# Graph attention with residual LayerNorm: one eviction for the transposed probabilities, an earlier preparation of x, epsilon's product from PSUM and the variance sum on GpSimd

## What was changed

There are four edits. The eight transposes of a tile signal once, and ScalarE takes all 1024 columns of the high part in one operation; VectorE's two low halves both wait for it. The two halves of x are prepared at steps -3 and 1 relative to the batch before instead of -1 and 2. Epsilon's product is formed for every tile right after its residual, with one factor from y and the other from the gather's PSUM tile (before: four tiles at once, both from y), and the next gather into that PSUM tile waits for this product instead of the residual. The sum of variance and epsilon's part for each four tiles moves from VectorE to GpSimd, ahead of the power.

```diff
--- before.py
+++ after.py
@@ -35,7 +35,7 @@
 Q = 4
 Y_SLOTS = 3 * Q
 PREP_FIRST = (0, 2)
-PREP = (-1, 2)
+PREP = (-3, 1)
 PE_MASKED = 0
 PLAIN = 3
 
@@ -185,6 +185,7 @@
         moments_ready = sem("moments_ready")
         eps_ready = sem("eps_ready")
         variance_ready = sem("variance_ready")
+        last_variance_ready = sem("last_variance_ready")
         std_ready = sem("std_ready")
         neg_mean_ready = sem("neg_mean_ready")
         shift_ready = sem("shift_ready")
@@ -532,7 +533,7 @@
             act.wait_ge(scores_ready, g + 1)
             if g >= ROW_SLOTS:
 
-                act.wait_ge(pT_ready, 2 * (g - ROW_SLOTS) + 2)
+                act.wait_ge(pT_ready, g - ROW_SLOTS + 1)
             act.activation(probs[:, g % ROW_SLOTS, :], neg_scores[:, g % ROW_SLOTS, :], ACT.Exp, bias=row_min[:, g:g + 1],
                            scale=-1.0).then_inc(probs_ready, 1)
 
@@ -547,25 +548,22 @@
 
                     pe.wait_ge(lo_ready, 2 * (g - 1) + j // Q + 1)
                 last = pe.transpose(ps_trans[:, j, :], probs[:, g % ROW_SLOTS, j * P:(j + 1) * P], ident[:, :])
-                if j % Q == Q - 1:
-                    last.then_inc(pT_ready, 1)
+            last.then_inc(pT_ready, 1)
 
         def split_high(act, g):
 
+            act.wait_ge(pT_ready, g + 1)
             if g >= 2:
 
                 act.wait_ge(pv_ready, g - 1)
+            act.activation(pT_hi[:, g % 2, :], ps_trans[:, :, :].rearrange("p t d -> p (t d)"), ACT.Copy,
+                           scale=P_SCALE).then_inc(hi_ready, 1)
+
+        def split_rest(dve, g):
+
+            dve.wait_ge(hi_ready, g + 1)
             for k in range(2):
                 half = slice(k * BANK, (k + 1) * BANK)
-                act.wait_ge(pT_ready, 2 * g + k + 1)
-                act.activation(pT_hi[:, g % 2, half], ps_trans[:, k * Q:(k + 1) * Q, :].rearrange("p t d -> p (t d)"),
-                               ACT.Copy, scale=P_SCALE).then_inc(hi_ready, 1)
-
-        def split_rest(dve, g):
-
-            for k in range(2):
-                half = slice(k * BANK, (k + 1) * BANK)
-                dve.wait_ge(hi_ready, 2 * g + k + 1)
                 dve.scalar_tensor_tensor(pT_lo[:, g % 2, half],
                                          ps_trans[:, k * Q:(k + 1) * Q, :].rearrange("p t d -> p (t d)"), P_SCALE,
                                          pT_hi[:, g % 2, half], op0=ALU.mult, op1=ALU.subtract).then_inc(lo_ready, 1)
@@ -611,10 +609,10 @@
                 pe.wait_ge(lo_ready, 2 * g + 2)
             if g >= G - 2:
 
-                pe.wait_ge(y_ready, g - 1)
+                pe.wait_ge(eps_ready, g - 1)
             elif g >= 1 and g != G - 3:
 
-                pe.wait_ge(y_ready, g)
+                pe.wait_ge(eps_ready, g)
             for j in range(T):
                 if g >= G - 2 and j % Q == 0:
 
@@ -647,24 +645,27 @@
             dve.wait_ge(stats_ready, g + 1)
             dve.bn_aggr(mean_var[:, g % Y_SLOTS, :], stats[:, g % Y_SLOTS, :]).then_inc(moments_ready, 1)
 
-        def eps_parts(dve, g, count):
+        def eps_parts(dve, g):
+
+            r = g % Y_SLOTS
+            dve.wait_ge(y_ready, g + 1)
+            dve.scalar_tensor_tensor(eps_part[:, r:r + 1], y[:, r, D:D + 1], EPS, gather_place(g)[:, D:D + 1],
+                                     op0=ALU.mult, op1=ALU.mult).then_inc(eps_ready, 1)
+
+        def variances(eng, g, count, signal):
 
             rows = slice(g % Y_SLOTS, g % Y_SLOTS + count)
-            dve.wait_ge(y_ready, g + count)
-            dve.scalar_tensor_tensor(eps_part[:, rows], y[:, rows, D], EPS, y[:, rows, D],
-                                     op0=ALU.mult, op1=ALU.mult).then_inc(eps_ready, 1)
-
-        def variances(dve, n, g, count):
+            eng.wait_ge(moments_ready, g + count)
+            eng.wait_ge(eps_ready, g + count)
+            eng.tensor_tensor(variance[:, g:g + count], mean_var[:, rows, 1], eps_part[:, rows], ALU.add).then_inc(signal, 1)
+
+        def inverse_std(pool, n, g, count):
 
             rows = slice(g % Y_SLOTS, g % Y_SLOTS + count)
-            dve.wait_ge(moments_ready, g + count)
-            dve.wait_ge(eps_ready, n + 1)
-            dve.tensor_tensor(variance[:, g:g + count], mean_var[:, rows, 1], eps_part[:, rows], ALU.add).then_inc(variance_ready, 1)
-
-        def inverse_std(pool, n, g, count):
-
-            rows = slice(g % Y_SLOTS, g % Y_SLOTS + count)
-            pool.wait_ge(variance_ready, n + 1)
+            if n < QUADS - 1:
+                pool.wait_ge(variance_ready, n + 1)
+            else:
+                pool.wait_ge(last_variance_ready, n - QUADS + 2)
             pool.tensor_tensor(std_inv[:, rows], variance[:, g:g + count], power[:, 0:count], ALU.pow).then_inc(std_ready, 1)
 
         def shifts(pool, n, g, count):
@@ -760,6 +761,7 @@
             make_mask(pool, 4)
             for g in range(G):
                 if g % Q == 2 and g >= Q:
+                    variances(pool, g - Q - 2, Q, variance_ready)
                     inverse_std(pool, g // Q - 1, g - Q - 2, Q)
                 if g % Q == 3 and g >= Q:
                     shifts(pool, g // Q - 1, g - Q - 3, Q)
@@ -892,32 +894,28 @@
                 if g >= 2:
                     moments(dve, g - 2)
                 if g in range(1, G - 1):
+                    eps_parts(dve, g - 1)
                     statistics(dve, g - 1)
-                if g % Q == 0 and g >= Q:
-                    eps_parts(dve, g - Q, Q)
-                if g % Q == 1 and g >= Q:
-                    variances(dve, g // Q - 1, g - Q - 1, Q)
                 if g + 2 < G - 1:
                     merge(dve, g + 2)
                 if g + 3 == G - 1:
                     merge(dve, g + 3)
-            eps_parts(dve, G - Q, 2)
-            variances(dve, QUADS - 1, G - Q, 2)
+            variances(dve, G - Q, 2, last_variance_ready)
             dve.tensor_scalar(faults[:, 3 * G:3 * G + 1], faults[:, 3 * G:3 * G + 1], A_LIMIT, None, ALU.is_ge)
             dve.tensor_scalar(faults[:, 0:G], row_min[:, :], MAX_LIMIT, None, ALU.is_ge)
             residual(dve, G - 2)
+            eps_parts(dve, G - 2)
             statistics(dve, G - 2)
-            eps_parts(dve, G - 2, 1)
             moments(dve, G - 2)
-            variances(dve, QUADS, G - 2, 1)
+            variances(dve, G - 2, 1, last_variance_ready)
             dve.tensor_scalar(faults[:, G:2 * G], row_min[:, :], -MAX_LIMIT, None, ALU.is_le)
             residual(dve, G - 1)
             statistics(dve, G - 1)
-            eps_parts(dve, G - 1, 1)
+            eps_parts(dve, G - 1)
             moments(dve, G - 1)
-            variances(dve, QUADS + 1, G - 1, 1)
+            variances(dve, G - 1, 1, last_variance_ready)
             normalise_last(dve, QUADS, G - 2)
-            dve.wait_ge(variance_ready, QUADS + 2)
+            dve.wait_ge(last_variance_ready, 3)
             dve.tensor_scalar(faults[:, 2 * G:3 * G], variance[:, :], VAR_LIMIT, -1.0, ALU.is_lt, ALU.mult).then_inc(faults_step, 1)
             normalise_last(dve, QUADS + 1, G - 1)
             dve.wait_ge(faults_step, 1)
```

## The program it belongs to

```
def _edge_scores(h, a_k):
    e = jnp.einsum('bid,bjd->bij', h * a_k[:, 0], h)
    return jax.nn.leaky_relu(e, negative_slope=0.2)
scores = jnp.where(adj == 1, _edge_scores(h, a_0), -9e15)      # ... adj == 2, 3, 4 with a_1, a_2, a_3
alpha = jax.nn.softmax(scores, axis=-1)
g = jnp.einsum('bij,bjd->bid', alpha, h)
out = layernorm(x + g)                                         # (v - mean) / sqrt(var + 1e-05)
```

## The kernel as it stood

| | |
|---|---|
| time, median of 3 runs | 254.48 us (254.41 to 256.03) |
| profiled execution: its time, its span | 254.55 us, 252.8 us |
| PE busy | 244.1 us (97%) |
| ACT busy | 236.1 us (93%) |
| DVE busy | 230.2 us (91%) |
| POOL busy | 219.2 us (87%) |
| granted TensorE clock, mean | 0.997 |
| ACT slope L514, 128x1024 from PSUM, x64 | 66.3 us, mean 1035 ns |
| DVE variance L662, x18 | 9.8 us, mean 545 ns |
| DVE epsilon L654, x18 | 8.8 us, mean 490 ns |
| idle before the PE weight loads of the transposes L549 | 16.3 us, of it 7.0 released by ACT's exponentials (14 times) |

### One profiled run, no edit

The page is one execution under the profiler, slowest core; times in us unless marked ns, Lnnn a source line. Parts: engine busy times, 40 slices in busy tenths (PEclk is TensorE's granted clock), DMA queues, the critical chain, the costliest instruction groups (busy, mean ns, idle before and its releaser), DMA issues.

```text
span 252.8 us, 6924 instructions
## 1 busy us (share of the span) xinstructions
PE 244.1 (97%) x2520; PEld 190.6 (75%) x2520; DVE 230.2 (91%) x528; ACT 236.1 (93%) x353; POOL 219.2 (87%) x190
## 2 busy tenths in 40 slices
PE   7899999999999999999999999999999999999982
PEld 3367887787788778778777877877787787778782
DVE  0669998999989999999989999899999999898986
ACT  3799988999999999999999999999999999999893
POOL 2849889899998999999898998989999898999723
PEclk9999999999999999999999999999999999999998
DMA  6999447946584955958378675957559454920104
GB/s 184 374 354 336 129 133 190 220 133 202 199 192 156 272 176 161 220 158 259 133 233 204 164 238 158 202 186 244 177 174 242 128 174 158 190 63 3 45 0 125
DMA packets 41713, 46.06 MB, mean 182 GB/s; under 512 B 16976, under 2 KB 33360, under 8 KB 41680
## 3 DMA queue, kind: packets, MB, share of 16 engines
q1 hardware_dynamic: 40864, 45.03, 62.4%
q10 hardware_dynamic: 816, 0.59, 0.7%
HBM read 37.75 MB, written 4.19 MB: 166 GB/s over the span
## 4 chain that ended last, share of the span: by engine, by line
PE 90%; ACT 3%; DVE 2%; DMA 2%; issue 1%; POOL 1%; POOLq 0%; SPq 0%; ACTq 0%; DVEq 0%
PE ps_edge L491 32%; PE ps_trans L549 22%; PE ps_out L626 11%; PE ps_out L623 11%; PE ps_out L625 11%; PE ps_prep L367 2%; DMA x_raw<-in_x 2%; DVE pT_lo L594 1%; ACT probs L536 1%; ACT sloped L514 1%; ACT pT_hi L561 1%; PE ps_out L780 1%; PE ps_edge L499 1%; DVE neg_scores L526 0%; POOL std_inv L668 0%
## 5 line engine op out<-in xcount | busy, mean ns | idle before, releaser
L472 POOL TENSOR_TENSOR sloped<-sloped,mask 128x1024 f32<-128x1024 f32 x60 | 128.0, 2134 | 15.4 <-ACT sloped L514 15.3
L491 PE MATMUL ps_edge<-hT 128*128 128x512 f16 x384 | 93.3, 379 | 0.8 <-DVE row_min L526 0.7
L623 PE MATMUL ps_out<-x_pair,pT_hi 128*128 128x129 f16 x496 | 87.1, 220 | 0.0
L626 PE MATMUL ps_out<-x_pair,pT_lo 128*128 128x129 f16 x496 | 87.1, 220 | 0.0
L625 PE MATMUL ps_out<-x_pair,pT_hi 128*128 128x128 f16 x496 | 87.0, 219 | 0.0
L569 DVE SCALAR_TENSOR_TENSOR pT_lo<-ps_trans,pT_hi 128x512 f16<-128x512 f32 x124 | 79.6, 683 | 7.8 <-ACT pT_hi L561 7.5
L526 DVE CUSTOM_DVE_ANT_0 neg_scores<-ps_edge,sloped 128x1024 f32<-128x1024 f32 x64 | 77.7, 1215 | 5.5 <-POOL sloped L472 3.4
L536 ACT ACTIVATE probs<-neg_scores,row_min 128x1024 f32<-128x1024 f32 x64 | 74.5, 1166 | 1.5
L514 ACT ACTIVATE sloped<-ps_edge 128x1024 f32<-128x1024 f32 x64 | 66.3, 1035 | 6.2 <-PE ps_edge L491 2.2
L549 PEld LDWEIGHTS ps_trans<-ident,probs 128*128 128x128 f32 x496 | 57.0, 141 | 16.3 <-ACT probs L536 7.0
L561 ACT ACTIVATE pT_hi<-ps_trans 128x512 f16<-128x512 f32 x124 | 68.0, 615 | 0.0
(11 more groups left out here) (65 smaller groups left out, 134.8 us busy)
## 6 DMA issues: line engine op xcount, KB each, us to landing
adj_in<-in_adj SPq DMA_DIRECT2D x63, 512.0 KB, 3.9
out<-y_out SPq DMA_DIRECT2D x15, 256.0 KB, 4.2
x_raw<-in_x SPq DMA_DIRECT2D x7, 512.0 KB, 5.4
x_raw<-in_x ACTq DMA_DIRECT2D x1, 256.0 KB, 3.6
x_raw<-in_x SPq DMA_DIRECT2D x1, 256.0 KB, 4.7
adj_in<-in_adj ACTq DMA_DIRECT2D x1, 256.0 KB, 4.5
adj_in<-in_adj SPq DMA_DIRECT2D x1, 256.0 KB, 5.8
x_pair<-hT SPq DMA_TRANSPOSE x14, 5.2
```

Source lines behind the costliest of these rows:

```text
L472: pool.tensor_tensor(sloped[:, g % 2, c:N], sloped[:, g % 2, c:N], mask[:, g % MASK_SLOTS, c:N], ALU.add).then_inc(masked_ready, 1)
L491: last = pe.matmul(z[:, c:c + BANK], hT[:, b % 2, kind, rows], hT[:, b % 2, m, c:c + BANK], start=start, stop=stop)
L623: pe.matmul(place[:, 0:D + 1], pT_hi[:, g % 2, pj], x_pair[:, b % 2, j, D:2 * D + 1], start=(j == 0), stop=False)
L626: last = pe.matmul(place[:, 0:D + 1], pT_lo[:, g % 2, pj], x_pair[:, b % 2, j, D:2 * D + 1], start=False, stop=(j == T - 1))
```

## A guess before measuring

TensorE was taken to bound the kernel, with about 3.3 us of waiting to win between steps 12 and 60; two thirds of it gave 254.5 - 2.2 = 252.3 us, range 250.6 to 255.2.

## Measured

Faster: a run takes 0.8% less time than it did.

The changed kernel took 253.41 us (median of 8 runs, shortest 252.70) against 254.68 us before (median of 8, shortest 254.41). The ratio, taken over the executions and not from the two medians (which give 0.995), is 0.992, 95% interval 0.989 to 0.9949. The shortest executions differ by 1.7 us and the two profiled ones by 1.85 us.

A forecast was written before the change was run, and what follows sets the result against it.

The forecast's parts named there:

- TensorE sets the pace, and only some 3.3 us of waiting in 48 steps can be won: Steps 12 to 60: TensorE's 48 steps and ten preparations fill 173.5 of 176.8 us, leaving about 3.3 us of waiting.
- The share of two thirds: Of the 3.3 us of TensorE waiting, two thirds was expected to go: 254.5 - 2.2 = 252.3 us.
- Start and tail hardly change: Outside the 48 steps from 60.09 to 236.87 us, the kernel's start and tail were expected to hardly change.
- The waits come from late exponentials or a late merge: TensorE's waits were placed at steps in which ScalarE's exponentials or VectorE's merge run late.
- One ScalarE operation instead of two is worth 0.05 to 0.2 us a step, as slack: ScalarE's two 615 ns halves become one operation like the 1035 ns slope, saving 0.05 to 0.2 us per step, only slack.
- The later low part costs 0.35 us, which VectorE's slack covers: The low part starts only after the whole high part, about 0.35 us later; VectorE's slack should cover it.
- A single-column product with a factor from PSUM takes about 0.15 us: On VectorE, four single-column epsilon products, estimated at 0.15 us each, replace one four-column product of 0.91 us.
- Preparations four steps apart spread ScalarE's extra work: Preparations four steps apart instead of three and five spread the extra ScalarE work evenly; no separate size given.
- GpSimd gets 0.3 us more per four steps: GpSimd gets about 0.3 us more per four steps, which brings it close to TensorE's pace.

## Review

### Why the prediction was right, and where its reasons were not

The change made the kernel 0.992 times as long (0.989 to 0.9949), 1.85 us between the two profiled executions, because TensorE waits less: from its first full step to its last edge products 4.3 us of waiting became 2.5 us, while its work per step stayed at 3.52 us. The saving comes from two edits acting together, the single ScalarE operation and the new epsilon and variance; with those two and the preparation left in place the kernel took 252.7 us, ratio 0.9907, no less a gain than the whole change.

- *TensorE sets the pace, and only some 3.3 us of waiting in 48 steps can be won.* Right, and it fixed the size: those 48 steps went from 176.78 to 174.67 us, of which 3.3 and 1.2 us are waiting. The forecast took two thirds of it, 2.2 us and 252.3 us; the runs gave 2.1 us there, and 253.41 us as median (shortest 252.70). The share of two thirds was not worked out from any step, so that it came this close is in part luck.
- *Start and tail hardly change.* Nearly: the steps ahead of those 48 lost 0.25 us, as the single ScalarE operation put 0.33 to 0.40 us of waiting into the second step of every kernel that has it, and none of the others waits there.
- *The waits come from late exponentials or a late merge.* Right, and the experiments separated them. Two steps after every preparation ScalarE was late, and TensorE lost 0.18 to 0.19 us as its transposes waited for the exponentials. Where a long epsilon product stood on VectorE behind a late start, the next edge products lost 0.2 us more waiting for the row minimum, which VectorE's merge of the scores gives.
- *One ScalarE operation instead of two is worth 0.05 to 0.2 us a step, as slack.* Right: 68.0 us became 63.4 us for 62 tiles, 0.07 us each. The wait behind a preparation fell from 0.19 to 0.06 us, about as much as two such steps save. Only this edit does that: without it, with the other two in place, 0.19 us stood in every fourth step and the waiting was 3.2 us.
- *The later low part costs 0.35 us, which VectorE's slack covers.* The size is right (in one and the same step the low part of the transposed probabilities began 0.38 us ahead of the edge products before and 0.06 us ahead with the ScalarE edit alone); the slack is there only in company. With the ScalarE edit alone the waiting rose from 4.3 to 5.6 us (0.8 us of it before a batch's first gather) and the ratio was 1.0034 (0.9999 to 1.0068): what the prompt exponentials gave was lost again behind the long epsilon product, where the row minimum came 0.25 us late. Beside the epsilon edit the same change took 1.0 us of waiting away (3.1 to 2.1 us).
- *A single-column product with a factor from PSUM takes about 0.15 us.* Right, 155 to 157 ns in all 62 cases, although nearly all of them ran wholly inside an operation of GpSimd. Before, four columns took 0.15 to 0.91 us; one from 91.45 to 92.36 us ended with GpSimd's mask operation (91.31 to 92.34). The same holds for the variance sum: in the four kernels that keep both on VectorE, all 86 of these operations that took over 0.25 us ended within 0.03 us of the end of a GpSimd operation. The Trainium skill, "SBUF — State Buffer", section "SBUF: two separate sides", says that a VectorE operation with two SBUF inputs and a GpSimd operation that reads SBUF exclude each other for a whole instruction; this trace agrees, with 0.91 us against 0.15 us. Width and operand changed together, so the runs do not say which of them freed the operation.
- *Preparations four steps apart spread ScalarE's extra work.* This step failed. Moved alone, the preparation left 0.19 us two steps behind each, in other steps; it won 1.4 us because in the steps with a long epsilon product VectorE's low part then began 0.53 us ahead of the edge products instead of 0.09, and the product took 0.47 us instead of 0.91, so that the row minimum was in time. Beside the epsilon edit, which removes that wait as well, it won nothing (3.1 us of waiting without it, 3.2 us with it).
- *GpSimd gets 0.3 us more per four steps.* The moved sum takes 0.20 us. VectorE's merge waited for GpSimd 16 times, 5.0 us in all, against 8 times and 3.4 us; in the one step compared with a bad step before, the row minimum was still there 0.24 us before it was needed.

What stays open: in the four kernels with the single ScalarE operation, and in the one with both other edits, some first gathers of a batch waited up to 0.8 us for the transfer that transposes x; what delays it was not tried. Each kernel has one trace, so differences of some 0.1 us in the waiting say little.

### What to carry to other kernels

With four engines within some per cent of the same pace, look step by step for the starts of the busiest engine's groups, and name each late start by what ended just before it: here two different waits hid in 0.4 us of one step. An edit that gives an engine slack can win nothing by itself when it delays the next engine (the ScalarE edit alone: ratio 1.0034, interval 0.9999 to 1.0068) and win once that one has slack too; and two edits that cure the same wait do not add (1.3 and 1.4 us alone, 1.1 us together). Look for short operations whose durations vary several times over (0.15 to 0.91 us here): the long ones ended together with an operation of another engine.

### What the runs showed of the hardware

The start differs between traces by more than most of these edits are worth: the first edge products begin at 8.16 to 8.25 us in five of the eight, and in the other three at 9.93 us (the moved preparation alone), 9.86 us (with the ScalarE edit) and 10.35 us (with the epsilon edit). PE's timeline of the kernel before, and under it that of the kernel with the ScalarE edit and the moved preparation, show the transposes of x's second half and the seven matmuls that keep TensorE busy until the first edge products:

```profile
5.93 0.66 PE L367 MATMUL ps_trans<-ident,x_raw 128*128 128x128 f32 x4 [0.39 <-DMA x_raw<-in_x]
6.42 1.67 PE L780 MATMUL ps_out<-warm 128*128 128x512 bf16 x7
```

```profile
5.96 1.11 PE L367 MATMUL ps_trans<-ident,x_raw 128*128 128x128 f32 x4 [0.38 <-DMA x_raw<-in_x]
6.87 3.19 PE L777 MATMUL ps_out<-warm 128*128 128x512 bf16 x7
```

x landed at the same time in both, and TensorE had been idle equally long, but in the second it ran at half the rate: one matmul of 512 columns began 0.43 us after the other instead of 0.22 us. The trace's first record of the granted clock, 1.00, stands at 5.72 us in the first and at 10.11 us in the second (at 3.93 to 5.72 us in the five early traces, at 9.70 to 10.11 us in the three late ones). In a stretch ahead of that record a view shows 1.00 too, so there the starts of the matmuls tell the rate and the clock column does not. The Trainium skill, "TensorE: Matmul & The Clock Gate", Part 1, gives the engine two levels, 1.2 and 2.4 GHz; this trace agrees, as 512 columns in 0.43 us are about 1.2 columns per ns and in 0.22 us about 2.4. Until 5.96 us TensorE had done the same in both, seven matmuls from 1.18 us and four transposes from about 4.5 us, so these rows do not show why the clock rose later. In the other two late traces x also landed later: TensorE idled 0.68 us (the moved preparation alone) and 1.06 us (with the epsilon edit) before these transposes.
